# Multiplying gathered expert rows on GpSimd and summing them on VectorE, in the second stage of a two-layer language-model tower

## The diff under test

In the second stage GpSimd gets a new piece per unit, `times`: it multiplies four gathered down rows with the token's 128 channels, in place, in one operation with the token broadcast over the rows. VectorE's `down`, which did four multiply-and-sum operations per unit (line 1855), becomes one plain sum of eight rows every second unit, and waits for GpSimd's multiplications where it waited for the gathers. The multiplications stand one unit ahead of where VectorE's dot products stood.

```diff
+        rows_times = sem("rows_times1")
@@ gpsimd
+            def times(y, i):
+                q, g = divmod(y, GROUPS)
+
+                def f(s, par):
+                    cut = slice(g * GS + 4 * i, g * GS + 4 * i + 4)
+                    if i == 0:
+                        wait_apart(pool, (weights_in, LOADS), (rows_in[g], 16 * GS * (LATE * s + q + 1)))
+                    pool.tensor_tensor(rows[:, cut, 0:P], rows[:, cut, 0:P],
+                                       fm[:, q, 0:P].unsqueeze(1).to_broadcast([P, 4, P]), ALU.mult).then_inc(rows_times, 1)
+                return f
+
             pieces = [(13 + 4 * j, 1, rope_q(j)) for j in range(4)] + [(15 + 4 * j, 1, rope_k(j)) for j in range(4)] \
-                + walk_pieces(gather, FFN_AT - GATHER_LEAD, range(4))
+                + walk_pieces(gather, FFN_AT - GATHER_LEAD, range(4)) + walk_pieces(times, FFN_AT - 1, range(4))
@@ vector
             def down(y, i):
-                q, g = divmod(y, GROUPS)
+                g = y % GROUPS
 
                 def f(s, par):
-                    if i == 0:
-                        dve.wait_ge(rows_in[g], 16 * GS * (LATE * s + q + 1))
-                    for j in range(g * GS + 4 * i, g * GS + 4 * i + 4):
-                        row = rows[:, j, 0:P]
-                        own.mark(V.tensor_tensor_reduce(row, row, fm[:, q, 0:P], 1.0, 0.0, ALU.mult, ALU.add, xd[:, j:j + 1]))
+                    cut = slice(g * GS + 8 * i, g * GS + 8 * i + 8)
+                    dve.wait_ge(rows_times, 4 * (LATE * GROUPS * s + y) + 2 * i + 2)
+                    own.mark(V.tensor_reduce(xd[:, cut], rows[:, cut, 0:P], AX, ALU.add))
                 return f
@@
-            late = walk_pieces(down, FFN_AT, range(4)) + walk_pieces(gelu_in_, FFN_AT + 4) + walk_pieces(weigh, FFN_AT + 5)
+            late = [ahead(4 * y + FFN_AT + 1 + 2 * i, down(y, i)) for y in range(LATE * GROUPS) for i in range(2)] \
+                + walk_pieces(gelu_in_, FFN_AT + 4) + walk_pieces(weigh, FFN_AT + 5)
```

## The computation

```python
w_down = w_down_embed[indices]                  # 8 heads x 8 chosen rows of 128 per token
w_up = w_up_embed[indices]
x = jnp.einsum('nd,nhkd->nhk', q_tok, w_down)   # 64 dot products per token
x = jax.nn.gelu(x)
vals = x * jax.nn.softmax(best_s, axis=-1)
out = jnp.einsum('nhk,nhkd->nd', vals, w_up)
```

## The kernel as it stood

| | |
|---|---|
| time, median of 3 runs (lowest to highest) | 7852.49 us (7839.14 to 7858.2) |
| profiled execution: time, span | 7856.94 us, 7855.1 us |
| TensorE matmul busy | 6479.3 us, 82% |
| VectorE busy | 6310.0 us, 80% |
| GpSimd busy | 4244.2 us, 54% |
| ScalarE busy | 3773.8 us, 48% |
| line 1855 on VectorE: idle ahead of it, waiting for the gathers to land | 294.2 us over the span, 32.3 us of it between 4400 and 7400 us |
| chain that ended last | VectorE 19%, TensorE 15%, issue 9%, GpSimd 5% |

### Its profile

How to read it: one execution, slowest core, us unless ns; L and a number is a source line. 1 busy time by engine, 2 the same in 40 slices (tenths; PEclk the granted TensorE clock), 3 DMA queues, 4 the chain that set the end, 5 groups by cost and what they waited for, 6 DMA issues and landing times. The chain is left out here.

```text
span 7855.1 us, 146159 instructions
## 1 busy us (share of the span) xinstructions
PE 6479.3 (82%) x43408; PEld 4388.7 (56%) x43408; DVE 6310.0 (80%) x27701; ACT 3773.8 (48%) x11186; POOL 4244.2 (54%) x4365
## 2 busy tenths in 40 slices
PE   6887888788888877887624899999999999999999
PEld 3444444444444444454423566677676677766766
DVE  5887788778888877888623499999898999999886
ACT  3444444444444444444322455555555555555542
POOL 1555555555555555555667776666666666665000
PEclk9998999899989999999766899999899999999985
DMA  1222222222222222222333332222222222222000
GB/s 48 82 79 80 75 83 78 78 76 82 77 79 79 78 80 76 83 76 82 92 105 103 103 99 83 81 82 83 80 84 81 86 85 82 82 81 72 4 2 3
DMA packets 255363, 597.81 MB, mean 76 GB/s; under 512 B 73512, under 2 KB 120748, under 8 KB 254384
## 3 DMA queue, kind: packets, MB, share of 16 engines
q0 software_dynamic: 198656, 541.33, 24.1%
q1 hardware_dynamic: 55856, 46.42, 1.9%
HBM read 568.59 MB, written 18.87 MB: 75 GB/s over the span
## 5 line engine op out<-in xcount | busy, mean ns | idle before, releaser
L434 POOL DMA_INDIRECT rows<-experts_dram,fm_of x2048 | 1971.1, 962 | 1106.0 <-issue 606.8
L1418 POOL DMA_INDIRECT rows<-experts_dram,fm x2048 | 2018.9, 986 | 954.7 <-issue 596.0
L1642 ACT ACTIVATE a_p<-SA,a_nmax 128x512 f32<-128x512 f32 x512 | 352.5, 689 | 1282.6 <-DVE a_nmax L1791 1282.6
L1855 DVE CUSTOM_DVE_ANT_0 rows<-rows,fm 128x128 f32<-128x128 f32 x2048 | 593.3, 346 | 303.8 <-DMA rows<-experts_dram,fm 294.2
L1585 PEld LDWEIGHTS U<-rows,ident 128*128 128x128 f32 x4096 | 590.2, 214 | 441.8 <-issue 264.3
L1585 PE MATMUL U<-rows,ident 128*128 128x128 f32 x4096 | 617.4, 301 | 211.2 <-ACT rows L1683 207.2
L760 ACT ACTIVATE rows<-rows,val 128x128 f32<-128x128 f32 x2048 | 694.6, 402 | 44.7 <-DVE val L1030 44.7
L689 ACT ACTIVATE nn<-np 128x128 f32<-128x128 f32 x512 | 158.4, 309 | 1115.9 <-DVE np L906 1115.9
L591 PE MATMUL S<-rows,ident 128*128 128x128 f32 x4096 | 610.2, 320 | 61.8 <-DVE fm_of L1038 31.5
L1683 ACT ACTIVATE rows<-rows,val 128x128 f32<-128x128 f32 x2048 | 647.0, 394 | 7.0 <-DVE val L1875 6.9
L1546 PE MATMUL SF<-k_f_seq,q_f_seq 64*128 64x512 f32 x1024 | 647.6, 716 | 0.2 <-ACT f_e L1658 0.2
(11 more groups left out here) (242 smaller groups left out, 14217.8 us busy)
## 6 DMA issues: line engine op xcount, KB each, us to landing
rows<-experts_dram,fm_of POOLq DMA_INDIRECT x2048
rows<-experts_dram,fm POOLq DMA_INDIRECT x2048
mid<-rec_of SPq DMA_DIRECT2D x64, 192.0 KB, 2.1
fm_of<-mid SPq DMA_DIRECT2D x32, 192.0 KB, 2.6
pe_rows<-pe_dram SPq DMA_DIRECT2D x64, 64.0 KB, 1.8
fm<-mid SPq DMA_DIRECT2D x32, 128.0 KB
out<-h_mid_seq SPq DMA_DIRECT2D x64, 64.0 KB
hidden<-fm_of SPq DMA_DIRECT2D x32, 64.0 KB, 2.8
```

Of the source, the lines that this page charges most:

```text
L434: pool.indirect_dma_start(out=rows[:, j, :], out_offset=None, in_=d["experts"], in_offset=bass.IndirectOffsetOnAxis(ap=idx_of(fm[mp])[:, j ...
L1418: pool.indirect_dma_start(out=rows[:, j, :], out_offset=None, in_=d["experts"], in_offset=bass.IndirectOffsetOnAxis(ap=fm[:, q, P + j:P + ...
L1855: own.mark(V.tensor_tensor_reduce(row, row, fm[:, q, 0:P], 1.0, 0.0, ALU.mult, ALU.add, xd[:, j:j + 1]))
```

## Measured

Change in run time: +4.2%.

| | before | after |
|---|---|---|
| time, median (lowest to highest), us | 7845.82 (7837.12 to 7858.2) | 8177.14 (8171.66 to 8184.77) |
| ratio, 95% interval | | 1.0419 [1.0403, 1.0435] |
| VectorE busy, us | 6310.0 | 6270.2 |
| GpSimd busy, us | 4244.2 | 4866.5 |

A forecast was written before the change was run, and what follows sets the result against it. The prediction took GpSimd to bound the kernel beside the rope additions and in the opening rounds, with VectorE waiting; +180 us for full rounds and +100 us for opening rounds gave +280 us, so 8130 us, range 7970 to 8320.

The forecast's parts named there:

- GpSimd becomes what VectorE waits for where the rope additions run: Second stage, beside rope additions: two units on GpSimd need about 14.7 us instead of 12.9 us, and VectorE waits for them.
- A product costs GpSimd 1.55 us: GpSimd's multiplication of 512 elements per unit: priced like a rope addition of that size, 1.55 us up to the next start.
- Opening rounds: Two opening rounds without attention, where GpSimd's gathers lead: 2 x 32 x 1.55 = +100 us.
- Rounds with attention: Some 14 full rounds: +16 us over nine unit pairs, about -3 us in the other 14 units; +180 us in all.
- VectorE saves 0.45 us in two units, so 100 us if GpSimd's work is absorbed, 7755 us: Strongest opposite case: GpSimd's waits absorb the multiplications, VectorE's saving stands, 14 x 16 x 0.45 = 100 us, 7755 us; faster 0.10.

## Review

### Why the prediction was right, and which of its terms were not

The change is slower because 512 more operations on GpSimd cost more than twice what VectorE gained: 241 us as GpSimd's own time and 183 us because they read SBUF while VectorE does, against 188 us gained. By runs: VectorE's half alone (sums in place of dot products, no products anywhere) took 7669.4 us, 188 us less than the 7857.9 us of the kernel before. With one memset of 1.29 us per unit added on GpSimd, which reads nothing, it took 7910.5 us, 241 us more. In that kernel GpSimd's list has no slack left: between 4900 and 7100 us its gathers waited 1.5 us for TensorE, against 267.5 us without the memsets. With a multiplication of 1.28 us in place of each memset, its product unused, it took 8093.9 us, another 183 us. The change itself, in which VectorE waits for the products and in which they stand at another place in GpSimd's list, took the rest, about 93 us: 1.0419 x 7857.9 = 8187 us.

The same steps read from the traces, with the change whose products stand one unit earlier, in us. SyncE loads the next sequence once per round of 32 units; up to the fourth load the pipeline fills, and the eleven rounds behind it have attention:

| | to the 4th load | 4th to 15th load | behind |
|---|---|---|---|
| before | 4714.1 | 2376.8 | 764.2 |
| VectorE's half alone | 4699.2 | 2219.8 | 748.3 |
| and memsets on GpSimd | 4828.7 | 2323.6 | 753.0 |
| and unused products instead | 4840.4 | 2486.6 | 777.6 |
| the change | 4856.6 | 2548.0 | 765.2 |
| the change, products one unit earlier | 4864.0 | 2478.9 | 764.6 |

In the eleven rounds VectorE was busy for 2205 us before and 2205 us after, though only for 2021 us with its half alone. What the sums saved, it lost again by standing still inside operations; the 171 us that the rounds grew are idle time (171 us before, 343 us after).

Point by point:

- "GpSimd becomes what VectorE waits for where the rope additions run." Right: two units take 13.8 us there on average over the eleven rounds, 12.9 us before, and GpSimd has no gap ahead of seven of a round's eight additions. VectorE waited 204 us for products in these rounds, some 130 us of it where the additions run.
- "A product costs GpSimd 1.55 us." Too much: 1.15 us. It starts at the end of a gather, so it fills the gap of 0.30 us that otherwise follows a gather, and a gap of 0.16 us follows it.
- "Opening rounds: two, 64 units, +100 us." The count was too small and the price too high, and what the term stands for came out at 142 us. Until the fourth load GpSimd did 133 products, those of about four rounds and not two; 133 x 1.15 = 153 us. That this stretch is GpSimd's time is shown by the memsets: they lengthened it by 130 us, multiplications by only 12 us more.
- "Rounds with attention: +16 us each where the additions run, -3 us elsewhere, about +180 us in all, as GpSimd's time." Right in size (eleven rounds lost 171 us), wrong in place and make-up. From the first to the last addition of a round, 14 units, it was 90.5 us before and 96.9 us after: +6.4 us, 0.9 us in two units where 1.8 us were forecast. From there to the next round's first addition, 18 units, it was 126.0 and 134.9 us: +8.9 us where a small gain was forecast. In make-up, GpSimd's time is 104 us (2219.8 to 2323.6), its reading of SBUF 163 us (to 2486.6), the rest 61 us (to 2548.0), less 157 us from VectorE's relief. The prediction had no term for the reading, and the reading falls on the stretch that was to lose nothing: with memsets and with unused products the 14 units took 96.8 and 97.4 us, the 18 units 114.3 and 129.0 us.
- "VectorE saves 0.45 us in two units, so 100 us if GpSimd's work is absorbed, 7755 us." Too small: 188 us. The dot products read two SBUF tensors and stood still beside the rope additions (1.35 us instead of 0.28 us, eight times a round); the sum reads one and does not. Nor was GpSimd's work absorbed: GpSimd still waited for TensorE, but 189 us in the eleven rounds instead of 316 us, and the rounds grew.

So the direction and GpSimd as the cause where the additions run were foreseen, but that 8130 us came as near to 8177 us as it did was partly luck: in the rounds with attention two terms that the prediction lacked nearly cancelled, the reading (163 us) and the part of the relief that it had not counted (157 us instead of 11 x 3 = 33 us).

That reading is the cause of the 183 us, and not something else in which a multiplication differs from a memset, rests on the records as well. VectorE forms the attention probabilities, `f_p`, once per unit from two SBUF tensors; between 4900 and 7100 us one took 1161 ns on average with unused products, 733 ns with memsets and 685 ns with VectorE's half alone. The 428 ns between the first two are 151 us over the 352 units of the eleven rounds, which took 163 us longer (2486.6 against 2323.6 us). VectorE was busy for 212 us more in these rounds (2301.7 against 2089.5 us) and idle for less (185 against 234 us), so waiting for TensorE or another engine does not explain the difference. The Trainium skill says on the page "SBUF — State Buffer", section "Who interferes with whom", that a VectorE instruction with two SBUF inputs contends with a GpSimd instruction that reads SBUF and not with one that only writes it, and that one with at most one SBUF input does not contend with GpSimd unless it runs in a mode that uses two ports. These traces agree: 1161 ns beside multiplications, 733 ns beside memsets, and the sums unchanged at 1211 to 1218 ns.

Open is how the last 93 us divide between lateness and position. With the products one unit earlier the kernel took 8139 us (ratio 1.0364), so by the times lateness is about 43 us of them; the wait in a stretch of 2200 us fell from 172.8 to 16.6 us, while `f_p` rose from 835 to 1098 ns. In the traces lateness accounts for all of the 61 us of the eleven rounds (2478.9 us, against 2486.6 us with unused products), but the execution traced there was the fastest of its four (8109 us). The unused products also stood at another place in GpSimd's list than the real ones, and with one more wait each; what that is worth no run shows.

### What to carry to other kernels

An engine that is busy for half of the span may still have no room in the stretch where work is added: count its stream there, issue gaps included, before giving it work. Work moved from VectorE to GpSimd came back here as lost time on VectorE, because GpSimd reads SBUF while VectorE's list is full of operations with two SBUF inputs; look for records longer than the same operation's shortest. An operation with one SBUF input in place of one with two was worth more here than its shorter duration told.

### What the runs showed of the hardware that was not expected

- VectorE's record begins ahead of GpSimd's and still waits. In the kernel after, one `f_p` began at 4856.28, 0.49 us before the record of the product that held it up (4856.77), while GpSimd's record shows the gather before it. With unused products one `f_p` took 3.60 us, beside two operations in a row, a product and a rope addition. That time counts as busy: VectorE's share in the page does not tell it from work.
- GpSimd pays too. In the eleven rounds of the kernel after, 36 gathers that followed a product or a rope addition began while an `f_p` of over 1 us was still ending; their median is 1.26 us, against 0.99 us for the other 316 that followed one.
- A memset does hold up some of VectorE's work. With memsets a normalization, `u_n`, of one 128x128 input and scalars took 1.98 us instead of 0.35 us (median); it ended 0.08 us behind a memset that ran from 5262.87. So the 183 us are what reading adds, and not all that GpSimd's operations do to VectorE.
- The rope addition of 512 elements took 1.40 us while dot products ran beside it, and 1.27 us with sums in their place.
